# State term of y accumulated in PSUM, and D on the diagonal of the masked decays, in the first stage of a four-stage kernel

## The diff under test

The product with the identity, `skip`, `t1`, `y1` and the 64-fold spread selector `sel_f` are gone. ET now spreads the cumulated decays of each head over all partitions (eight steps over the 384 later tokens, not four over 512), and VectorE multiplies them by C, two heads at a time (`ce`). State times `ce` goes into the bank of the masked product, head by head, 64 columns wide. POOL once lays D times the identity into the space of `un` (`on_diag`) and adds it to `el` after each M.

```diff
 # steps (each engine walks them)
-            for f in range(KI):
-                yield "ET", f
+            for h in range(H1):
+                yield "ET", h
...
 # POOL
-                    if what == "ZP":
-                        pool.wait_ge(sems["xs"], t + 1)
-                        pool.tensor_tensor(heads(skip(t)), heads(xs[:, t, :]),
-                                           rows[:, 0, :].unsqueeze(2).broadcast_to([P, H1, D1]), ALU.mult)\
+                    if what == "WL" and t == 0:
+                        pool.wait_ge(sems["const"], 6)
+                        pool.tensor_tensor(on_diag[:, :, :], ident[:, :].unsqueeze(1).broadcast_to([P, H1, P]),
+                                           rows[:, 0, :].unsqueeze(2).broadcast_to([P, H1, P]), ALU.mult)\
+                            .then_inc(sems["diag"], 1)
+                    if what == "M":
+                        pool.wait_ge(sems["diag"], 1)
+                        pool.wait_ge(sems["m"], t + 1)
+                        pool.tensor_tensor(el[:, t, :, :], el[:, t, :, :], on_diag[:, :, :], ALU.add)\
                             .then_inc(sems["skip"], 1)
...
 # ScalarE
-                        act.activation(et[:, t, :], bank_of("et", t)[:, :], ACT.Exp).then_inc(sems["et"], 1)
+                        act.activation(ce[:, t, :], bank_of("et", t)[:, 0:LATER], ACT.Exp).then_inc(sems["et"], 1)
...
 # VectorE
+                    if what == "ET" and t % 2:
+                        dve.wait_ge(sems["cT"], 1)
+                        dve.wait_ge(sems["et"], t + 1)
+                        dve.tensor_tensor(ce[:, t - 1:t + 1, :], ce[:, t - 1:t + 1, :],
+                                          cT[:, P:TOK].unsqueeze(1).broadcast_to([P, 2, LATER]), ALU.mult)\
+                           .then_inc(sems["ce"], 1)
...
-                            dve.tensor_tensor(y1[:, :, :], yd, t1[:, :, :], ALU.add).then_inc(sems["y1"], 1)
...
-                        dve.tensor_tensor(y2[:, :, :], y1[:, :, :] if t else yd, zs[:, :, tok], ALU.mult)\
+                        dve.tensor_tensor(y2[:, :, :], by_feature(bank_of("yd", t)[:, :]), zs[:, :, tok], ALU.mult)\
...
-                            dve.tensor_tensor(t1[:, :, :], by_feature(bank_of("yo", t + 1)[:, :]), et[:, :, next_tok], ALU.mult)\
...
 # TensorE
-                        pe.matmul(claim(pe, "et", t)[:, :], sel_f[:, 2 * t:2 * t + 2, :].rearrange("p a d -> p (a d)"),
-                                  cum[:, :], start=True, stop=True).then_inc(sems["et_full"], 1)
+                        pe.matmul(claim(pe, "et", t)[:, 0:LATER], sel[:, t, :], cum[:, P:TOK],
+                                  start=True, stop=True).then_inc(sems["et_full"], 1)
...
-                        if t != 1:
-                            from_state(max(t, 1))
                         out = claim(pe, "yd", t)
                         pe.wait_ge(sems["skip"], t + 1)
-                        for f in range(KI):
-                            pe.matmul(out[:, f * P:(f + 1) * P], skip(t)[:, f * P:(f + 1) * P], ident[:, :],
-                                      start=f == 0, stop=False, skip_group_check=True)
-                        pe.wait_ge(sems["m"], t + 1)
+                        if t:
+                            pe.wait_ge(sems["st"], t)
+                            pe.wait_ge(sems["ce"], H1 // 2)
                         for h in range(H1):
-                            at = h % 2 * D1
-                            ins = pe.matmul(out[at:at + D1, h // 2 * P:(h // 2 + 1) * P], xs[:, t, h * D1:(h + 1) * D1],
-                                            el[:, t, h, :], start=False, stop=True, skip_group_check=True)
+                            own = out[h % 2 * D1:(h % 2 + 1) * D1, h // 2 * P:(h // 2 + 1) * P]
+                            if t:
+                                pe.matmul(own, st[:, t - 1, h * D1:(h + 1) * D1], ce[:, h, (t - 1) * P:t * P],
+                                          start=True, stop=False, skip_group_check=True)
+                            ins = pe.matmul(own, xs[:, t, h * D1:(h + 1) * D1], el[:, t, h, :], start=not t, stop=True,
+                                            skip_group_check=True)
```

More of the change, by code:

```diff
@@ L1578, in mamba @@
         keep_da, sel = route_const.keep_w, route_const.sel
-        sel_f = c.sb("sel_f", [P, H1, D1], F32R)
         stats = c.sb("stats", [P, NT, 6])
@@ L1602, in mamba @@
         junk = last[:, 4 * P:5 * P]
-        et = c.sb("et", [P, KI, TOK])
+        LATER = TOK - P
+        ce = c.sb("ce", [P, H1, LATER])
         never, ident_r = c.sb("never", [P, P], F32R), c.sb("ident_r", [P, P], F32R)
@@ L1609, in mamba @@
         sd = staged[:, WB:WB + INNER]
-        t1, y1 = (staged[:, WB + i * INNER:WB + (i + 1) * INNER].rearrange("p (k l) -> p k l", k=KI) for i in (1, 2))
         y2 = past_hi[:, WZ:WZ + INNER].rearrange("p (k l) -> p k l", k=KI)
@@ L1618, in mamba @@
             "decay_full", "decay", "carried", "el_full", "el", "et_full", "et", "g_full",
-            "m", "skip", "xdec", "yo_full", "st_full", "yd_full", "sd", "t1", "st", "y1", "y2", "y_hi", "y_lo", "v_full",
+            "m", "skip", "diag", "xdec", "st_full", "yd_full", "sd", "st", "ce", "y2", "y_hi", "y_lo", "v_full",
             "w2_hi")}
@@ L1695, in mamba @@
                 "ST": [(("st", t), "st", t + 1)] * (t < NT - 1),
-                "Y": [(("yo", max(t, 1)), "t1", max(t, 1))] * (t != 1) + [(("yd", t), "y1" if t else "y2", t if t else 1)],
+                "Y": [(("yd", t), "y2", t + 1)],
                 "V": [(("v", t), addn.s_sum, t + 1)],
@@ L1723, in mamba @@
         FIRST = 3
-        def skip(t):
-            return (un, uT)[t // 2].rearrange("p a n -> p (a n)")[:, t % 2 * INNER:(t % 2 + 1) * INNER]
+        on_diag = un[:, :, :].rearrange("p t n -> p (t n)").rearrange("p (h l) -> p h l", h=H1)
         def heads(ap):
@@ L1843, in _ @@
                 route_const.spread(act)
-                act.activation(sel_f[:, :, :], route_const.pick[:, 0:H1].unsqueeze(2).broadcast_to([P, H1, D1]), ACT.Copy)\
-                   .then_inc(sems["sel"], 1)
                 split_hi(range(1))
@@ L2042, in _ @@
                     if what == "Y":
-                        tok, next_tok = (slice(t_ * P, (t_ + 1) * P) for t_ in (t, t + 1))
-                        yd = by_feature(bank_of("yd", t)[:, :])
+                        tok = slice(t * P, (t + 1) * P)
                         dve.wait_ge(sems["yd_full"], t + 1)
                         if t:
-                            dve.wait_ge(sems["t1"], t)
-                            dve.tensor_tensor(y1[:, :, :], yd, t1[:, :, :], ALU.add).then_inc(sems["y1"], 1)
-                            dve.wait_ge(sems["y1"], t)
                             dve.wait_ge(sems["y_hi"], t)
@@ L2052, in _ @@
                         dve.wait_ge(sems["zs"], KI)
-                        dve.tensor_tensor(y2[:, :, :], y1[:, :, :] if t else yd, zs[:, :, tok], ALU.mult)\
+                        dve.tensor_tensor(y2[:, :, :], by_feature(bank_of("yd", t)[:, :]), zs[:, :, tok], ALU.mult)\
                            .then_inc(sems["y2"], 1)
[L2055 to L2060, removed]
-                            dve.tensor_tensor(t1[:, :, :], by_feature(bank_of("yo", t + 1)[:, :]), et[:, :, next_tok], ALU.mult)\
-                               .then_inc(sems["t1"], 1)
                         dve.wait_ge(sems["y_hi"], t + 1)
@@ L2133, in _ @@
                         out = claim(pe, "el", t)
-                        pe.wait_ge(sems["sel"], 2)
+                        pe.wait_ge(sems["sel"], 1)
                         pe.wait_ge(sems["const"], 6)
@@ L2165, in _ @@
                     if what == "Y":
-                        def from_state(chunk_):
-                            out = claim(pe, "yo", chunk_)
-                            pe.wait_ge(sems["st"], chunk_)
-                            for f in range(KI):
[L2170 to L2173, removed]
-                        if t != 1:
-                            from_state(max(t, 1))
                         out = claim(pe, "yd", t)
                         pe.wait_ge(sems["skip"], t + 1)
-                        for f in range(KI):
-                            pe.matmul(out[:, f * P:(f + 1) * P], skip(t)[:, f * P:(f + 1) * P], ident[:, :],
-                                      start=f == 0, stop=False, skip_group_check=True)
-                        pe.wait_ge(sems["m"], t + 1)
+                        if t:
+                            pe.wait_ge(sems["st"], t)
+                            pe.wait_ge(sems["ce"], H1 // 2)
                         for h in range(H1):
-                            at = h % 2 * D1
-                            ins = pe.matmul(out[at:at + D1, h // 2 * P:(h // 2 + 1) * P], xs[:, t, h * D1:(h + 1) * D1],
-                                            el[:, t, h, :], start=False, stop=True, skip_group_check=True)
+                            own = out[h % 2 * D1:(h % 2 + 1) * D1, h // 2 * P:(h // 2 + 1) * P]
```

(1 more changed line is left out.)

## What the kernel has to compute

```python
Y_diag = einsum('bclhn,bcshn,bhcls,bcshp->bclhp', C, B, L, x)   # L = exp(segsum(A)), lower triangle
states = einsum('bclhn,bhcl,bclhp->bchpn', B, decay_states, x)
new_states = einsum('bhzc,bchpn->bzhpn', decay_chunk[...], states)
Y_off  = einsum('bclhn,bchpn,bhcl->bclhp', C, new_states, exp(A_cumsum))
y = (Y_diag + Y_off) + x * D[None, None, :, None]                # 8 heads of 64, state of 128
y = y * silu(z)
return u + einsum('bse,de->bsd', y, out_proj_w)
```

## Baseline

| | |
|---|---|
| time, median of 2 | 260.11 us |
| profiled execution, its time | 260.21 us |
| its span (slowest core, 6) | 258.5 us |
| PE busy | 231.7 us (90%) |
| DVE busy | 168.2 us (65%) |
| ACT busy | 156.8 us (61%) |
| POOL busy | 135.0 us (52%) |
| mean granted TensorE clock, by core | 0.973 to 0.991 |

### One profiled run, no edit

One profiled execution on the slowest core, in us unless ns is written; L12 is line 12 of the kernel. 1 busy time (PEld: TensorE's weight loads), 2 busy tenths in 40 slices (PEclk: granted clock), 3 DMA queues, 4 the chain that ended last, 5 costly groups with the idle time before them and its releaser, 6 DMA issues. The chain is left out here.

```text
span 258.5 us, 4390 instructions; the slowest of 8 cores (256.7 to 258.5 us)
## 1 busy us (share of the span) xinstructions
PE 231.7 (90%) x1535; PEld 191.8 (74%) x1535; DVE 168.2 (65%) x360; ACT 156.8 (61%) x307; POOL 135.0 (52%) x172
## 2 busy tenths in 40 slices
PE   7799999987799896799798899988999699999981
PEld 7688778975576665488477554566999699999981
DVE  3884593768568999847466332482548876777764
ACT  6558775247457776845347988727587166466521
POOL 5136394456019776548760545674555265696202
PEclk9999999999799999979999999999999979999999
DMA  5996000000000000000399700000006333350001
GB/s 139 345 326 235 3 3 0 3 0 0 3 3 0 1 0 0 1 3 0 108 283 321 265 0 4 0 3 3 0 3 232 110 147 126 134 230 3 1 0 41
DMA packets 3333, 19.88 MB, mean 77 GB/s; under 512 B 1008, under 2 KB 1264, under 8 KB 2032
## 3 DMA queue, kind: packets, MB, share of 16 engines
q1 hardware_dynamic: 3312, 19.61, 22.7%
HBM read 19.34 MB, written 0.26 MB: 76 GB/s over the span
## 5 line engine op out<-in xcount | busy, mean ns | idle before, releaser
L86 PE MATMUL ffn_bank<-ffn_xT_hi,all_w_lo 128*128 128x256 f32 (+2 forms) x136 | 40.0, 294 | 0.0
L320 POOL TENSOR_TENSOR all_w_lo<-all_w,third_w_hi 128x512 fp32r<-128x512 f32 x16 | 22.4, 1433 | 14.9 <-ACT third_w_hi L316 14.9
L320 POOL TENSOR_TENSOR all_w_lo<-all_w,ffn_w_hi 128x512 fp32r<-128x512 f32 x16 | 22.0, 1409 | 14.5 <-ACT ffn_w_hi L316 14.5
L437 ACT ACTIVATE ffn_h_hi<-ffn_h 128x512 fp32r<-128x512 f32 x16 | 10.1, 632 | 28.2 <-DVE ffn_h L519 28.2
L86 PEld LDWEIGHTS ffn_bank<-ffn_xT_hi,all_w_lo 128*128 128x128 f32 (+1 forms) x136 | 26.2, 193 | 0.5
L1299 POOL TENSOR_TENSOR ffn_h_lo<-ffn_h,ffn_h_hi 128x512 fp32r<-128x512 f32 x14 | 18.9, 1354 | 8.0 <-ACT ffn_h_hi L1353 7.9
L84 PE MATMUL ffn_bank<-ffn_xT_hi,ffn_w_hi 128*128 128x256 f32 x64 | 19.0, 297 | 2.2 <-DVE ffn_h L519 2.2
L891 POOL TENSOR_TENSOR attn_at<-attn_at,attn_tri 128x256 f32<-128x256 f32 (+1 forms) x12 | 10.9, 914 | 17.8 <-ACT attn_at L951 17.8
L522 DVE TENSOR_TENSOR ffn_h_lo<-ffn_h,ffn_h_hi 128x512 fp32r<-128x512 f32 x16 | 11.8, 735 | 11.2 <-ACT ffn_h_hi L437 11.2
L85 PE MATMUL ffn_bank<-ffn_xT_lo,ffn_w_hi 128*128 128x256 f32 x64 | 18.8, 293 | 0.0
L84 PE MATMUL ffn_bank<-ffn_xT_hi,third_w_hi 128*128 128x256 f32 x64 | 18.0, 282 | 0.7 <-DVE ffn_xT_lo L250 0.7
(11 more groups left out here) (376 smaller groups left out, 764.7 us busy)
## 6 DMA issues: line engine op xcount, KB each, us to landing
all_w<-w SPq DMA_DIRECT2D x8, 1536.0 KB, 8.4
all_w<-w SPq DMA_DIRECT2D x1, 3216.0 KB, 19.0
attn_staged<-w SPq DMA_DIRECT2D x3, 512.0 KB, 9.0
all_w<-w SPq DMA_DIRECT2D x1, 1024.0 KB, 20.2
all_x<-x SPq DMA_DIRECT2D x2, 256.0 KB, 3.6
attn_staged<-w SPq DMA_DIRECT2D x1, 280.0 KB, 6.2
out<-all_x SPq DMA_DIRECT2D x2, 128.0 KB, 1.8
all_carry<-carry SPq DMA_DIRECT2D x1, 0.5 KB, 9.8
```

Source lines behind the costliest of these rows:

```text
L86: return pe.matmul(out, w_lo, x_hi, start=False, stop=stop, skip_group_check=True)
L320: return eng.tensor_tensor(self.lo[:, at, cols], self.staged[:, at, cols], self.hi[e % len(self.hi)][:, cols], ALU.subtract)
```

## On the chip

Change in run time: +3.8%.

The changed kernel takes 269.47 us, the median of 9 runs, against 260.05 us before: a ratio of 1.0381, 95% interval 1.0358 to 1.0404. It is 9.4 us slower, and 269.47 lies above the range that was forecast. The profiled execution took 269.26 us with a span of 267.4 us (slowest core 0). In one of the ten runs of the last experiment, and in one of the nineteen of the kernel before beside it, the four cores of one die ran at a lower granted clock (274.09 and 276.43 us); the ratios leave these runs out, and without them the medians of 260.49 and 260.17 us would be 260.40 and 260.14 us.

A forecast was written before the change was run, and what follows sets the result against it. TensorE was taken to set the pace of the stage's end. A 5.7 us delay of the first projection, less 2 and 0.7 us behind it, left about 3: 260.1 + 3 + 1.7 (clock) = 264.8 us, range 261 to 268.5.

The forecast's parts named there:

- POOL's adds stand ahead of the scaled states: POOL's program order: the add over 128x1024 precedes the scaled state (1.04 us) that VectorE's state sum waits for.
- four new multiplies: VectorE, ahead of the first output projection: four multiplies over 768 elements, priced by 1.21 us for 1024, add 3.6 us.
- A gain behind that projection: Behind the first output projection: 2 us of TensorE passes and 0.7 us of VectorE come back.
- The delay of the first output projection: Of 9.8 us added ahead of it, VectorE's idle time absorbs part; the projection starts 5.7 us later.
- first state sum later, behind add and scaled state: VectorE's first state sum, begun at 31.94, is 2.7 us late, since add and scaled state end near 34.6.
- second wait for add and scaled state: A second POOL add and scaled state, between VectorE's mask multiply and state sum, add 3.5 us.
- idle time of 4.12 us used up: VectorE's idle 4.12 us before the first gating absorbs part of the 9.8 us added.
- The price of POOL's add: POOL's add over 128x1024, priced by the nearest POOL operation on two full operands: 2.51 us.
- The passes: TensorE gains about 4 us in the stage from removed passes of about 1.05 us; two lie behind the first projection.
- The addition that VectorE lost: Behind the first output projection VectorE loses one addition of the 0.69 us class, a gain of 0.7 us.
- The clock: TensorE idle over 5 us; a granted clock of 0.57 for 4 us, as after an earlier hole, costs about 1.7 us.
- The strongest way to the other side: Way to not slower: POOL's add and multiplies halve or fit idle time, slack holds, TensorE's 4 us come through; 256.5 us.

The follow-up runs named there:

- the last experiment: Changed kernel with all its work, POOL's scaled states first and its adds held back behind VectorE's two-SBUF-operand operations; 260.49 us, ratio 0.9994.
- the state's part alone: Changed kernel, but D times x by POOL's product and TensorE's identity as in the kernel before, no add by POOL; 264.85 us, ratio 1.0177.

## Review

### Why the prediction was wrong

The time was forecast as 264.8 us, within 261 to 268.5; it is 269.47 us. That the kernel becomes slower, and that POOL's adds stand ahead of the scaled states that VectorE waits for, was right. The step that failed is the work of VectorE ahead of the first output projection, above all its four new multiplies (C times the spread decays): 3.6 us were forecast and 5.68 us measured, because they were taken to run whatever POOL does. A gain behind that projection did not come either. Of the 4.7 us that were missed, 2.65 lie ahead of the first projection, 1.4 behind it and the rest in what was not followed.

**The main cause of the measured outcome** is that VectorE is held by POOL ahead of the first output projection, which starts 8.35 us late, in two ways: it waits for POOL's adds because they stand ahead of the scaled states in POOL's program order (3.63 and 3.62 us of idle time), and its operations on two SBUF operands do not proceed while POOL works (one multiply took 3.155 us for 0.95). With all of the change's work kept, but POOL's scaled states first and its adds held back until VectorE was through most of these operations, the kernel took 260.49 us, level with the kernel before: 9.0 of the changed kernel's 9.4 us are gone. With only the order of adds and scaled states turned, it took 265.13 us. So order is worth 4.3 us, and the meetings with POOL, with the low clock that follows from the late projection, another 4.6 us; in that second step the first projection moved up by 4.4 us, and multiplies, weight splits and first low part of y together became 4.4 us shorter.

**The delay of the first output projection** was forecast as 5.7 us and is 8.35 us (45.34 to 53.69). VectorE's last mask multiply (step M) ended at 38.88 us before (43.00 less 4.12 of idle time) and ends at 50.59 us after, 11.7 us later, where 9.8 were forecast:

| term of VectorE, us | forecast | measured |
|---|---|---|
| first state sum later, behind add and scaled state | 2.7 | 3.37 |
| four new multiplies | 3.6 | 5.68 |
| second wait for add and scaled state | 3.5 | 3.62 |
| weight split that no longer meets POOL (2.34 to 1.28) | none | -1.06 |
| idle time of 4.12 us used up | -4.12 | -4.12 |
| first low part of y (0.69 to 1.75) | none | +1.06 |

The weight splits form the low parts of the weights, and the state sum adds the scaled state. The last line stands behind the idle time. That it and the gain of the weight splits, neither of them forecast, cancel is luck. The measured terms add up to 8.55 us; 0.2 of them were hidden, since before the change TensorE had products of its own until the first projection and began it 0.26 us behind the low part, and after it 0.06 us. The price of POOL's add was sized well from the nearest two-operand row: 2.51 us forecast, 2.35 to 2.38 us measured where nothing met it. The order was right too. What failed is the multiplies: they were priced by a mask multiply of 1.21 us, which reads one operand from PSUM and keeps its time beside POOL (two took 2.34 us beside the scaled state and products before). As their own work the 3.6 us were right, 3.56 us where nothing met them. But in the changed kernel three of the four take 0.95 us and one takes 3.155 us: it begins at 37.92 us, and POOL's second add stands across it until 40.26 us. The same happens to the weight splits at 27.72 us while POOL lays out the diagonal (2.24 for 1.29 us; 0.6 us of the first line of the table), and to the first low part of y, which begins at 51.88 us and ends 0.55 us after POOL's last add, at 53.63 us. The kernel before shows it too: two weight splits at 35.41 us took 2.34 us beside POOL's products D times x, and 1.29 us at 27.76 us, where POOL was idle.

```profile
27.76 1.29 DVE L1956 TENSOR_TENSOR attn_w_lo<-attn_staged,attn_w_hi 128x512 fp32r<-128x512 f32 x2 [4.12 <-ACT attn_w_hi L1831]
...
35.41 2.34 DVE L1956 TENSOR_TENSOR attn_w_lo<-attn_staged,attn_w_hi 128x512 fp32r<-128x512 f32 x2
...
35.71 2.94 POOL L1816 TENSOR_TENSOR attn_uT<-attn_xs,attn_staged 128x512 f32<-128x512 f32 x2
```

That it is the meeting and not the multiplies' own work was shown by one pair of runs. With the state's part alone and POOL's products D times x where they were, the multiplies took 6.41 us and the kernel 264.85 us; with the same products moved ahead of them, 3.56 us and 261.36 us. The product with silu(z), which reads one operand from PSUM, took 0.68 us although an add ran beside it. The Trainium skill, page SBUF — State Buffer, section "Who interferes with whom", says that a VectorE instruction with two SBUF inputs contends with a GpSimd instruction that reads SBUF, that the port pair which the two share is an exclusive lock, and that the order of issue decides who blocks. The traces agree, with 3.155 against 0.95 us for the multiply that was issued behind the add.

**Behind the first projection** 2 us of TensorE passes and 0.7 us of VectorE were to come back, and 1.7 us to go to the granted clock behind TensorE's hole, its idle stretch ahead of that projection: 1 us of gain in all. Measured from the first projection's products to the last projection's: 13.50 us before, 13.90 after, a loss of 0.4 us.
- The passes gave 0.86 us for each of two chunks (4.85 to 3.99 us), 1.7 us: near the forecast, which took 1.05 us for a pass where passes followed each other by 0.89 and 0.99 us before. Mixing the 64-wide state products with the masked products did not slow either: both together took 1.97 us for chunk 1 (44.13 to 46.10), and masked products alone 1.09 us.
- The addition that VectorE lost gave nothing in full: the high part of the last chunk waits for the projection before it, not for VectorE (it starts at 65.84 us, as that projection ends), and the last wait shrank by 0.17 us only (from the third projection's products to the last's, 55.05 to 58.84 us before and 63.97 to 67.59 us after). This step was wrong. In the kernel before, the last high part started at 57.14 us and the projection ahead of it had ended at 56.82 us, so no more than 0.3 us was to be had.
- The clock took 2.3 us (6.29 against 3.99 us for the same work), where 1.7 were forecast. With TensorE kept busy in the hole, the stretch took 11.63 us for 13.90, the same 2.27 us, and the kernel 267.91 us. The granted clock was 0.53 in the hole of 4.48 us and 0.50 in the 2.9 us behind it, near the lower of its two levels, 1.2 of 2.4 GHz; with TensorE kept busy it was 1.00 behind the same place. The Trainium skill, page TensorE: Matmul & The Clock Gate, section "What's actually happening", has these as the only two levels and an idle TensorE as what brings the lower one. The trace agrees, with 0.50 behind the hole and 1.00 where it was filled.

Sum: 8.35 + 0.4 = 8.75 us at the last projection. The profiled executions differ by 9.05 us, the medians by 9.42 us; the rest of 0.3 to 0.7 us lies in the later stages or between executions and was not followed.

**The strongest way to the other side** was that adds and multiplies take half the time or fit into idle time, for 256.5 us. It did not come even where they were made to fit, at 260.49 us: the last projection, held by a low part that met POOL's next-stage split, gave TensorE's saving away. No run held that split back too, so whether the saving then shows is open.

### What to carry to other kernels

Before work is moved to POOL, go through VectorE's operations in the same stretch and mark those with both operands in SBUF: here each of them waited for the POOL operation that it met, or held it, so price what meets by the POOL row and not by a VectorE row that reads PSUM. Then look at what stands behind the new work in POOL's own program and who waits for it: here the same four adds of 2.4 us made a kernel of 269.47 us in one place and of 260.49 us in another. And look at whoever feeds the last product of a stage: even in the kernel of 260.49 us TensorE's shorter chunks did not show, since it waited 2.23 us for the last low part of y and ran the last products at a granted clock of 0.55.

### What was not expected of the hardware

- A meeting stretches both sides: POOL's add took 2.98 us where VectorE's multiply had begun 0.23 us ahead of it, and 2.35 to 2.38 us otherwise; two POOL products took 3.47 us beside the multiplies, for 2.04 us before.
- Waiting shows as busy time, not idle: the multiply of 3.155 us stands as one instruction, and VectorE's busy share in that stretch looks full. Minimum and maximum of one line show it: 946, 949 and 3155 ns (minimum, median, maximum) in the line's own view.

```profile
L2032 DVE TENSOR_TENSOR attn_ce<-attn_ce,attn_cT x4: 946/949/3155, 37.0 to 41.9; 128x768 f32<-128x768 f32 x4
```

- POOL's product of the identity and D, both spread over 128x1024, took 1.90 us, beside a VectorE split; the add of two full operands of that size took 2.35 to 2.38 us.
